# Third graph layer: sums kept in SBUF by shift matmuls, with the node stage run inside the edge stage

### What is the reference?

```python
# third layer: graph convolution
h = x @ W
norm = dinv[src] * dinv[dst]
out = segment_sum(norm[:, None] * h[src], dst, N) + b
x = layernorm(x + leaky_relu(out, 0.2))
# fourth layer: attention with four heads
xw = x @ W3; el = xw @ Wl.T; er = xw @ Wr.T
e = exp(leaky_relu(el[src] + er[dst], 0.2))
rowsum = segment_sum(e, src, N)
w = e / maximum(rowsum, 1e-12)[src]
out = stack([segment_sum(w[:, k:k+1] * xw[dst], src, N) for k in range(4)], axis=1)
x = layernorm(x + elu(out + b3).reshape(N, 256))
```

### Which lines change?

The third layer's sums no longer go to DRAM. For each group, VectorE makes two further masks (`move`) from a table `shift` that is computed at the start; TensorE multiplies them by `agg`, which moves the window's rows to the two 128-node blocks that it covers, and VectorE adds the result to two blocks of the SBUF array `acc`. The node stage runs inside the edge stage: per two groups one block of nodes, five pairs of groups behind the edges, with its loads and stores issued by SyncE. Three of the 50 blocks are left for after the last group. GpSimd issues only the gathers. A group's eight masks become one instruction. The old node stage stays as a branch that is entered only where a flag says so; the flag's sum also counts groups that come too late for the order of blocks. The zeroing of `acc2` ahead of the first layer goes into another branch of that kind. In the fourth layer, VectorE's four additions of a group, which stood between the other steps of the next group, come together behind that group's payload.

```diff
@@ gnn_kernel
         node_qkv(nc, A, T.ident, tiles, T.q_tab, T.qs_tab, T.kv_tab, T.zeros,
-                 [T.acc0, T.acc2])
+                 [T.acc0])
...
-        edge_layer2(nc, A, T)
-        node_after2(nc, A, T.ident, tiles, T.acc2, ...)
+        edge_layer2(nc, A, T, tiles)
+        node_after2_far(nc, A, T, T.ident, tiles, T.acc2, ...)
@@ edge_layer2, GpSimd
-            with pool.Fori(0, Q - 1) as b:
-                for h in range(4):
-                    gathers(b * 4 + h + 2, b + (h + 2) // 4, (h + 2) % 4)
-                    add(b * 4 + h, h)
...
+            with pool.Fori(0, Q) as b:
                 for h in range(4):
+                    pool.wait_ge(s_ix[h], (b + 1) * 16)
+                    pool.sem_inc(s_go, 1)
+                    for u in range(G):
+                        pool.indirect_dma_start(xs4[:, h, u, :], None, T.hs_tab,
+                                                bass.IndirectOffsetOnAxis(isrc4[:, h, u:u + 1], 0)).then_inc(s_tile[h][u], 16)
@@ edge_layer2, TensorE
+            def aligned(g, h):
+                pe.wait_ge(s_move, g + 1)
+                pe.wait_ge(s_agg, g + 5)
+                pe.wait_ge(s_acc, g + 1)
+                for v in range(2):
+                    done = nc.tensor.matmul(ps_s[:, h % 2, v * H:(v + 1) * H], move[:, h % 2, v, :], agg[:, h % 2, :],
+                                            start=True, stop=True)
+                done.then_inc(s_sh, 1)
...
+            def pair(p, b, hh):
+                j, k = slot(p, hh)
+                g, h = p * 2, hh * 2
+                sums(g, b, h, range(0, G // 2))
+                if since(p, 1):
+                    aligned(g - 1, (h + 3) % 4)
+                if since(p, LAG + 1):
+                    project(j - 1)
+                sums(g, b, h, range(G // 2, G))
+                sums(g + 1, b, h + 1, range(0, G // 2))
+                aligned(g, h)
+                sums(g + 1, b, h + 1, range(G // 2, G))
+                if since(p, LAG):
+                    turn(j, k)
@@ edge_layer2, VectorE
+            def masks(g, h):
+                dve.wait_ge(s_red, g + 1)
+                dve.wait_ge(s_sh, g + 1)
+                dve.sem_inc(s_go, 1)
+                nc.vector.tensor_tensor(hot[:, h % 2], T.iota_row[:, None, :].to_broadcast([P, G, P]),
+                                        T.off_f[:, ds(g * G, G)][:, :, None].to_broadcast([P, G, P]),
+                                        ALU.is_equal).then_inc(s_hot, 1)
+                nc.vector.tensor_tensor(move[:, h % 2], T.iota_row[:, None, :].to_broadcast([P, 2, P]),
+                                        T.shift[:, ds(g * 2, 2)][:, :, None].to_broadcast([P, 2, P]),
+                                        ALU.is_equal).then_inc(s_move, 1)
+            def add(g, h):
...
+                dve.wait_ge(s_sh, g + 3)
+                dve.wait_ge(s_acc, g + 2)
...
+                nc.vector.tensor_tensor(T.acc[:, ds(q[0], 2), 0:H], T.acc[:, ds(q[0], 2), 0:H],
+                                        ps_s[:, h % 2, :].rearrange("p (v d) -> p v d", v=2), ALU.add).then_inc(s_acc, 1)
...
+            def pair(p, b, hh, last=False):
+                j, k = slot(p, hh)
+                g, h = p * 2, hh * 2
+                masks(g + 1, h + 1)
+                if since(p, LAG):
+                    scale_of(j, k)
+                if since(p, 1):
+                    add(g - 1, h + 3)
+                if since(p, LAG):
+                    state(j, k)
+                if not last:
+                    masks(g + 2, h + 2)
+                add(g, h)
+                if since(p, LAG):
+                    normed(j, k)
@@ edge_layer3, VectorE
+                logits(g, b, h, h4)
+                if not last:
+                    turned(g + 1, b * 2 + (h4 + 1) // 2, 1 - h)
+                payload(g, h, h4, 0)
+                payload(g, h, h4, 1)
                 if not start:
                     blocks = load_blocks(nc, T, g - 1, mybir.EngineType.DVE)
-                logits(g, b, h, h4)
-                if not start:
-                    adds(g - 1, blocks, (0,))
-                if not last:
-                    turned(g + 1, b * 2 + (h4 + 1) // 2, 1 - h)
-                if not start:
-                    adds(g - 1, blocks, (1,))
-                payload(g, h, h4, 0)
-                if not start:
-                    adds(g - 1, blocks, (2,))
-                payload(g, h, h4, 1)
-                if not start:
-                    adds(g - 1, blocks, (3,))
+                    adds(g - 1, blocks, range(NL))
                 if not last:
                     straight(g + 1, 1 - h)
```

More of the change, by code:

```diff
@@ L184, in gnn_kernel @@
         T.far = keep("far", [1, 1], I32)
+        T.shift = keep("shift", [P, NG * 2])
+        T.first = keep("first", [1, NG], I32)
         T.cut = keep("cut", [P, ET])
@@ L1882, in edge_layer2 @@
         hot = ph.sb("hot", [P, 2, G, P])
-        off2 = ph.sb("off2", [P, 2, G])
+        move = ph.sb("move", [P, 2, 2, P])
         agg = ph.sb("agg", [P, 2, H])
+        w = ph.sb("w", [P, 2, WC])
+        wT = ph.sb("wT", [DOUT, 2, P])
+        wlr = ph.sb("wlr", [DOUT, 2 * HEADS])
+        bias = ph.sb("bias", [P, H])
+        x = ph.sb("x", [P, 2, 2, H])
+        dcol = ph.sb("dcol", [P, 2])
+        t = ph.sb("t", [P, 4, H])
+        yhat = ph.sb("yhat", [P, 2, H])
+        xT = ph.sb("xT", [P, 2, P])
@@ L1885, in edge_layer2 @@
+        xr = ph.sb("xr", [P, 2, WC])
+        stats = ph.sb("stats", [P, 6])
+        mv = ph.sb("mv", [P, 2])
+        rstd = ph.sb("rstd", [P, 3])
+        el_res = ph.sb("el_res", [P, NT, HEADS])
+        rest = ph.sb("rest", [P, 2, NT, HEADS])
         ps_a = ps_m
+        ps_s = ph.ps("ps_s", [P, 2, 512])
+        ps_t = ph.ps("ps_t", [P, 512])
+        ps_y = ph.ps("ps_y", [P, 512])
         s_ix = ph.sems("ix", 4)
-        s_hot, s_red, s_agg = (ph.sem(n) for n in ("hot", "red", "agg"))
@@ L1925, in near_pe @@
-        def near_pe(pe):
[L1926 to L1932, removed]
+        s_x, s_x3, s_xs = ph.sems("x", 2), ph.sems("x3_", 2), ph.sems("xs", 2)
@@ new lines, in edge_layer2, with halves @@
+        (s_hot, s_red, s_agg, s_move, s_sh, s_acc, s_w, s_wp, s_wc, s_dc, s_part, s_y, s_free, s_stats, s_var, s_sqrt,
+         s_rinv, s_norm, s_t, s_xT, s_ys, s_xr, s_el) = (
+            ph.sem(n) for n in ("hot", "red", "agg", "move", "sh", "acc", "w", "wp", "wc", "dc", "part", "y", "free",
+                                "stats", "var", "sqrt", "rinv", "norm", "t", "xT", "ys", "xr", "el"))
+        Q = NG // 4
+        def halves(eng, pair):
+            for p in range(6):
+                pair(p, p // 2, p % 2)
+            with eng.Fori(3, Q) as b:
+                for hh in range(2):
+                    pair(b * 2 + hh, b, hh)
@@ new lines, in slot, with since, sources, rows_of @@
+        def slot(p, hh):
+            return p - LAG, (hh + LAG) % 2
+        def since(p, k):
+            return not isinstance(p, int) or p >= k
+        def near_sp(sp):
+            sp.dma_start(w[:, :, 0:DOUT], A["W3"].rearrange("(c p) n -> p c n", p=P)).then_inc(s_w, 16)
+            sp.dma_start(wT[:], A["W3T"].rearrange("k (c n) -> k c n", c=2)).then_inc(s_w, 16)
+            sp.dma_start(wlr[:, 0:HEADS], A["WrT"]).then_inc(s_w, 16)
+            sp.dma_start(wlr[:, HEADS:], A["WlT"]).then_inc(s_w, 16)
+            sp.dma_start(bias[:], bcast_rows(A["b2"], P)).then_inc(s_w, 16)
+            for k in range(2):
+                sp.sem_inc(s_x3[k], 16)
+                sp.sem_inc(s_xs[k], 16)
+            def sources(g, h):
+                sp.wait_ge(s_agg, g + 1)
+                sp.dma_start(isrc4[:, h, :], A["src_cols"][:, ds(g * G, G)]).then_inc(s_ix[h], 16)
+            def rows_of(j, k):
+                sp.wait_ge(s_free, j + 1)
+                sp.sem_inc(s_go, 1)
+                for c, tab in enumerate((T.hs_tab, T.x2_tab)):
+                    sp.dma_start(x[:, k, c:c + 1, :], tiles(tab)[:, ds(j, 1), :]).then_inc(s_x[k], 16)
+            def payload(j, k):
+                sp.wait_ge(s_xr, j + 2)
+                sp.sem_inc(s_go, 1)
+                sp.dma_start(tiles(T.xr_tab)[:, ds(j, 1), :], xr[:, k:k + 1, 0:XR]).then_inc(s_xs[k], 16)
+            def state(j, k):
+                sp.wait_ge(s_norm, j + 1)
+                sp.sem_inc(s_go, 1)
+                sp.dma_start(tiles(T.x3_tab)[:, ds(j, 1), :], yhat[:, k:k + 1, :]).then_inc(s_x3[k], 16)
+            def pair(p, b, hh, edges=True):
+                j, k = slot(p, hh)
+                if since(p, LAG - 1):
+                    rows_of(j + 1, 1 - k)
+                if since(p, LAG + 1):
+                    payload(j - 1, 1 - k)
+                if edges:
+                    sources(p * 2 + 4, hh * 2)
+                if since(p, LAG):
+                    state(j, k)
+                if edges:
+                    sources(p * 2 + 5, hh * 2 + 1)
+            for h in range(4):
+                sources(h, h)
+            for p in range(6):
```

(182 more changed lines are left out.)

273 lines of the change are left out of this document (158 added, 115 removed).

### What did one profiled run look like?

How to read it: one execution, slowest core, us unless ns; L and a number is a source line. 1 busy time by engine, 2 the same in 40 slices (tenths; PEclk the granted TensorE clock), 3 DMA queues, 4 the chain that set the end, 5 groups by cost and what they waited for, 6 DMA issues and landing times. The chain is left out here.

```text
span 6657.8 us, 100182 instructions
## 1 busy us (share of the span) xinstructions
PE 5268.2 (79%) x22447; PEld 3711.4 (56%) x22448; DVE 3531.4 (53%) x8475; ACT 2414.0 (36%) x4846; POOL 3878.1 (58%) x3760
## 2 busy tenths in 40 slices
PE   4779999999769999997999678888883666666660
PEld 2446666666438888886888433333333455555540
DVE  7468888888434444444885511111116455555547
ACT  0258888888417777775003500000001100000002
POOL 1147777777306777775000077777772677777770
PEclk8889999999759999999999755555555677777775
DMA  1667777777667767776992344444445222222252
GB/s 43 240 198 218 217 218 218 219 219 218 205 239 225 220 214 224 223 225 200 306 306 83 114 104 105 105 106 105 106 106 169 79 72 71 71 72 72 73 61 81
DMA packets 533804, 1057.11 MB, mean 159 GB/s; under 512 B 148253, under 2 KB 243329, under 8 KB 533737
## 3 DMA queue, kind: packets, MB, share of 16 engines
q0 software_dynamic: 227424, 577.31, 31.1%
q1 hardware_dynamic: 306313, 479.04, 23.5%
HBM read 793.33 MB, written 261.77 MB: 158 GB/s over the span
## 5 line engine op out<-in xcount | busy, mean ns | idle before, releaser
L2020 POOL DMA_INDIRECT e_xr<-xr_tab,e_idst x928 | 1014.0, 1093 | 290.5 <-issue 282.2
L1931 PE MATMUL e_ps_m<-e_xs,e_hot 128*128 128x256 f32 x1664 | 971.8, 692 | 207.8 <-DVE e_hot L1952 137.6
L1028 POOL DMA_INDIRECT e_kv<-kv_tab,e_isrc x832 | 877.8, 1055 | 323.9 <-issue 227.5
L1479 POOL DMA_INDIRECT msg_tab<-e_msg,e_ipos x832 | 837.6, 1007 | 310.2 <-issue 231.6
L1903 POOL DMA_INDIRECT e_xs<-hs_tab,e_isrc x832 | 806.2, 969 | 254.4 <-issue 236.9
L1931 PEld LDWEIGHTS e_ps_m<-e_xs,e_hot 128*128 128x128 f32 x1664 | 405.2, 303 | 774.0 <-issue 496.0
L1520 PE MATMUL e_ps_f<-e_w,e_hid 128*128 128x256 f32 x3328 | 802.0, 385 | 0.0
L2046 PE MATMUL e_ps_m<-e_pay,e_hot 128*128 128x260 f32 x1856 | 688.7, 549 | 6.7 <-DVE e_pay L2103 6.7
L1520 PEld LDWEIGHTS e_ps_f<-e_w,e_hid 128*128 128x128 f32 x3328 | 613.0, 193 | 69.0
L2046 PEld LDWEIGHTS e_ps_m<-e_pay,e_hot 128*128 128x128 f32 x1856 | 519.1, 287 | 133.8 <-issue 7.1
L2036 PE MATMUL e_ps_e<-el_b,e_hotT 128*128 x2784 | 195.0, 174 | 450.9 <-DVE e_hotT L2079 450.8
(11 more groups left out here) (325 smaller groups left out, 10864.0 us busy)
## 6 DMA issues: line engine op xcount, KB each, us to landing
c_mg<-msg_tab SPq DMA_DIRECT2D x116, 1032.0 KB
e_rowl<-lo_rows SPq DMA_DIRECT2D x116, 512.0 KB
e_ea<-in_ea20T_dram SPq DMA_DIRECT2D x416, 128.0 KB
e_rowd<-dstf_rows SPq DMA_DIRECT2D x104, 512.0 KB
msg_tab<-pad SPq DMA_DIRECT2D x110, 258.0 KB, 4.3
e_ea<-in_ea64T_dram SPq DMA_DIRECT2D x104, 256.0 KB
e_win<-qs_tab SPq DMA_DIRECT2D x104, 256.0 KB
e_win<-x1s_tab SPq DMA_DIRECT2D x104, 256.0 KB
```

The costliest lines, as they stand in the source:

```text
L1028: pool.indirect_dma_start(kv2[:, h % 2, u, :], None, T.kv_tab, bass.IndirectOffsetOnAxis(isrc[:, h, u:u + 1], 0)).then_inc(s_tile[h % 2][u ...
L1479: pool.indirect_dma_start(T.msg_tab, bass.IndirectOffsetOnAxis(ipos[:, h, u:u + 1], 0), msg[:, h % 2 * G + u, :], None).then_inc(s_sent[h ...
L1931: nc.tensor.matmul(ps_a[:, h % 2, 0:H], hot[:, h % 2, u, :], xs4[:, h, u, :], start=(u == 0), stop=(u == G - 1)).then_inc(s_red, 1)
L2020: pool.indirect_dma_start(xr[:, h, u, :], None, T.xr_tab, bass.IndirectOffsetOnAxis(idst[:, h, u:u + 1], 0)).then_inc(s_tile[h], 16)
```

### What were the times without the change?

| what | value |
|---|---|
| time, median of 3 runs | 6654.01 us (6648.59 to 6660.29) |
| the profiled execution: time, span | 6659.31 us, 6657.8 us |
| busy share of the span: PE, DVE, ACT, POOL | 79%, 53%, 36%, 58% |
| mean granted TensorE clock | 0.796 |

### Did it help?

Faster: a run takes 3.9% less time than it did.

The changed kernel takes 6394.68 us (median of 4 runs, 6391.63 to 6396.09); the kernel before takes 6655.7 us with one more run beside it. The ratio is 0.9608, 95% interval 0.9591 to 0.9625: 261 us less.

What follows compares the result with a forecast made beforehand. The prediction took GpSimd's issues to bound both edge stages, with TensorE behind; 70 us from the edge stage, 130 from the node stage, 5 from zeroing and nothing in the fourth layer made 205 us: 6450 us, between 6395 and 6545.

Steps and rivals of the forecast that it cites:

- GpSimd sets the pace of the third layer, and the addition's issue slot goes: Third layer's edge stage: GpSimd's eight gathers and one addition per group set the pace; removing the addition gains 70 us net.
- the 115 us forecast for the additions: Third layer: GpSimd's time for all additions, which the change takes away.
- the 45 us forecast for gathers slowed by VectorE: Third layer: added VectorE work slows the eight gathers by 0.45 us per group, 45 us together.
- TensorE only seems full: Third layer: TensorE's 9.88 us per group is waiting for rows; with added work about 9 of 10.6 us, behind GpSimd.
- the 2.7 us forecast for the added work: Third layer, per group: TensorE's four shift matmuls and its share of the transposes and projections.
- The rival by which each matmul really takes 0.62 us at the half clock: Third layer: TensorE's 9.88 us is real; about 13.5 us per group, 230 us more against 135 gained, about 6750; slower: 0.04.
- The node stage leaves the serial path: Between third and fourth layers: a node stage of about 170 us shrinks to about 40 us, so 130 us go.
- 40 us for the rest: Node stage: what remains serial, namely three blocks, the last stores and an extra phase, about 40 us.
- The skipped zeroing gives 5 us: Ahead of the first layer: not zeroing the old table may give 5 us.
- The new order of additions changes no sum there: nothing: Fourth layer: GpSimd is the limit too, and reordering VectorE's additions gains nothing.

### Why the prediction had the right direction and missed 55 us

The kernel got 261 us faster, mainly because the node stage between the third and fourth layers no longer stands alone: the gap between the two layers' gathers fell from 184 to 31 us. With the node stage put back behind the edge stage, the sums still in SBUF, the gap was 176 us and the kernel took 6568 us, where the changed kernel by its ratio would take some 6404 on that chip. Without the additions in DRAM the third layer's gathers took 73 us less from first to last, and the order of VectorE's additions in the fourth layer gave 40 us.

- **GpSimd sets the pace of the third layer, and the addition's issue slot goes: right, 70 us forecast, 73 measured.** With one plain store per group added to GpSimd's queue, which nothing waits for, the gathers' span grew by 61.7 us, and the stores' issue took 61.8 us. That the number fits so well is in part luck: of the 115 us forecast for the additions only 105 lay between the first and the last gather, and of the 45 us forecast for gathers slowed by VectorE the trace shows 31.
- **TensorE only seems full: right, but a matmul was put too short.** I had read from the gathers' starts that TensorE waits for rows inside what the trace showed as 9.88 us of busy time per group, and put a matmul at 0.35 us at the half clock, because four of them fell into a stretch of 1.40 us that was busy throughout. Such a stretch also counts matmuls that it cuts. The starts in the fourth layer lie 0.433 us apart at that clock, and the shift matmuls' 0.427. So 16 take about 6.8 us and not 5.6 to 6.2; with the 2.7 us forecast for the added work that is an estimate of 9.5 us of the 10.5 measured per group, less room than I thought, but enough. With the shift matmuls and the node work added TensorE records 274 us of waits for gathers, at a granted clock of 0.80. The rival by which each matmul really takes 0.62 us at the half clock, and the kernel about 6750, falls by the 0.427.
- **The node stage leaves the serial path: right, but 130 us were forecast and 153 measured.** I read about 170 us for the stage from slices 166 us wide, and guessed 40 us for the rest; the gathers' starts give 184 and 31. Of the 184, 11 us were the last three additions and their waits. The three blocks left over took about 4 us each in the trace.
- **The skipped zeroing gives 5 us: not seen.** The first layer's first gather, behind the stage that held the zeroing, started at 406.6 us instead of 404.7, and the third layer's first gather 1.6 us later than before, after waiting 11 us longer for its row numbers; among the executions of one code that start varies by up to 8 us. The new table of shifts is made ahead of the first layer too, so what the zeroing took by itself stays open.
- **"The new order of additions changes no sum there: nothing": wrong, and this is the step that failed.** I had the limit right, GpSimd's gathers, and had seen that VectorE lengthens them, but took that as an average over VectorE's work. A gather that starts while VectorE runs one of its long operations on SBUF operands (payload, mask, transposed mask) waits for the end of that operation and finishes 0.82 us after it; so the order of VectorE's work decides how many gathers are caught. In the old order these long operations caught 438 gathers in 116 groups, nearly four to a group; in the new one 150, of which the payload held 114. Another 82 were held near a short operation, and what holds those stays open. With the old order put back in the changed kernel the gathers' span grew by 48 us and the time by about 39; the new order alone took 37 us off the span in the kernel before and 43 off its time. The payload and the mask cut into pieces of 128x256 took another 34 us off the span, about 45 off the time, with more VectorE work than before.

By the two traces the forecast gain of 205 us lacks 40 us for the order, 23 for the gap and 3 for the third layer, and has 6 too many up to the third layer's first gather and behind the fourth layer: together the 265 us by which the two spans differ.

### What carries over to other kernels?

Where GpSimd's descriptor work is the limit, count its instructions first: each one taken out is worth its whole slot, also one that nothing waits for. Then look at what VectorE runs when each gather starts: long operations on SBUF operands should be cut short or stand together, so that they catch few gathers or hold them briefly, and a reordering on an engine with slack can be worth 40 us. A serial stage's length is better read from the starts of the instructions on either side than from slices of the strip, and a matmul's time from the starts of several in a row that wait for nothing, not from how many fall into a short stretch.

### What did the runs show of the hardware that I had not expected?

- An engine's total work did not tell how much it disturbs another. With the node work taken off VectorE, the third layer's gathers took 1031 ns on average instead of 1006; with 48 us more payload work in shorter pieces, the fourth layer's took 1008 instead of 1049.
- GpSimd's issue time depends on the kind of DMA: 594 ns for a plain store of 128 rows of 1 KB, 1037 ns for the same size with accumulation at an address read from a table, about 945 ns for an unhindered indirect gather. Whether the accumulation or the address makes the store longer was not tried.
- TensorE's granted clock rose in the third layer though it waits more openly. The stage before, and then after the change (stretch, us, busy us and instructions of PE, PEld, DVE, ACT and POOL, granted clock, DMA share, GB/s):

```profile
3839.00:5001.00 1162.00, 967.41 (x1657) 403.71 (x1658) 191.00 (x923) 39.07 (x102) 909.77 (x932) 0.54 0.43 105
```

```profile
3840.00:4930.00 1090.00, 811.48 (x2346) 495.79 (x2347) 373.29 (x825) 76.47 (x289) 836.50 (x832) 0.80 0.42 119
```

The mean went from 0.54, nearly always the lower level of 1.2 GHz, to 0.80, a mix of the two levels, with 2346 matmul instructions in place of 1657. What makes the chip grant more was not tried. The stage's length is set by GpSimd at either: in the kernel before, 45 us at a clock of 0.50 (from 4830 us) and 45 us at 0.65 (from 4920 us) passed 65 and 66 matmul instructions.
